# Scores and row maxima of attention from six part products in two partition strips

## What was changed

Of the nine part products the three smallest are dropped, so that six are left: 6 x 8 = 48 contraction rows, 51 with the three of the maximum. Heads 0 to 7 lie in partitions 0 to 50 and heads 8 to 15 in partitions 64 to 114. A stage takes two heads of each strip (0, 1 from the lower and 2, 3 from the upper), and its turns go 0, 2, 1, 3. The first maxima of the masked layers take two turns of two heads where one turn took four. The parts are written to DRAM with their repetitions, and loaded by two transfers for each half, and the maximum's rows by two transfers for each stage. The rows of the output weights are put in the new order of heads.

```diff
--- before.py
+++ after.py
@@ -20,8 +20,11 @@
 NG = H // HG
 VW = 32
 NPART = 3
-KROWS = NPART * NPART * HD
+Q_PARTS, K_PARTS = (0, 0, 0, 1, 1, 2), (0, 1, 2, 0, 1, 0)
+KROWS = len(Q_PARTS) * HD
 KAUG = KROWS + NPART
+STRIPS, STRIP = 2, 64
+HS = H // STRIPS
 LN_EPS = 1e-05
 E0, F0, TOP0 = 16, 512, 4
 E1, F1 = 8, 512
@@ -44,6 +47,20 @@
 HALVES = 2
 
 
+BY_TURNS = (0, 2, 1, 3)
+
+
+class Head:
+
+
+
+    def __init__(self, g, j):
+        strip, self.column = j // 2, g * (HG // STRIPS) + j % 2
+        self.index = strip * HS + self.column
+        lo = strip * STRIP
+        self.parts, self.scored = slice(lo, lo + KROWS), slice(lo, lo + KAUG)
+
+
 class Batch:
 
 
@@ -110,24 +127,24 @@
 def causal_score_blocks():
 
     w = [T - P * k for k in range(NT)]
-    first = [[(j, 0, 0)] for j in range(HG)]
-    second = [[(j, 1, 0), (j, 3, w[1])] for j in range(HG)]
+    first = [[(j, 0, 0)] for j in BY_TURNS]
+    second = [[(j, 1, 0), (j, 3, w[1])] for j in BY_TURNS]
     third = [[(2 * i, 2, 0), (2 * i + 1, 2, w[2])] for i in range(HG // 2)]
     return [first, second, third]
 
 
 def full_score_blocks():
-    return [[[(j, k, 0)] for j in range(HG)] for k in range(NT)]
+    return [[[(j, k, 0)] for j in BY_TURNS] for k in range(NT)]
 
 
 def causal_max_slots():
 
-    out = [(0, [0, 1, 2, 3]), (1, [0, 1]), (1, [2, 3])]
-    return out + [(q, [j]) for q in (2, 3) for j in range(HG)]
+    out = [(q, pair) for q in (0, 1) for pair in ([0, 1], [2, 3])]
+    return out + [(q, [j]) for q in (2, 3) for j in BY_TURNS]
 
 
 def full_max_slots():
-    return [(q, [j]) for q in range(NT) for j in range(HG)]
+    return [(q, [j]) for q in range(NT) for j in BY_TURNS]
 
 
 def build(nc, a, out, layers=(0, 1, 2, 3)):
@@ -185,7 +202,7 @@
                 flat = flat.bitcast(dt)
             if len(shape) == 2:
                 return flat
-            names = "abcd"[:len(shape) - 1]
+            names = "abcde"[:len(shape) - 1]
             return flat.rearrange(f"p ({' '.join(names)}) -> p {' '.join(names)}",
                                   **{k: s for k, s in zip(names[1:], shape[2:])})
 
@@ -244,8 +261,8 @@
             L.bq, L.bk = carve([P, 1]), carve([P, 1])
             L.bv = carve([P, D])
             L.spread_at = used[0]
-            L.Qx = [carve([P, H, T], BF16) for _ in range(copies)]
-            L.Kx = [carve([P, H, T], BF16) for _ in range(copies)]
+            L.Qx = [carve([P, HS, T], BF16) for _ in range(copies)]
+            L.Kx = [carve([P, HS, T], BF16) for _ in range(copies)]
             L.spread_end = used[0]
             L.probs = carve([P, p_ring, T])
             L.Vx = [carve([P, NT, H, VW]) for _ in range(copies)]
@@ -255,23 +272,23 @@
             L.ks = carve([P, NPART, T], BF16)
             L.mx = carve([P, 2, NT, HG])
             L.mr = carve([P, NT, HG])
-            L.nm = carve([P, 2, NT, NPART, HG], BF16)
+            L.nm = carve([P, 2, NT, STRIPS, NPART, HG // STRIPS], BF16)
             L.nmT = carve([NPART * HG, 2, T], BF16)
             L.oT = carve([P, T])
             L.rec = carve([P, NT, HG])
             L.att = carve([P, NT, D])
             L.attT = carve([P, T])
-            L.qd = nc.dram_tensor(f"q_parts{n}", [HD, NPART, H, T], BF16, kind="Internal").ap()
-            L.kd = nc.dram_tensor(f"k_parts{n}", [NPART, HD, H, T], BF16, kind="Internal").ap()
+            L.qd = nc.dram_tensor(f"q_parts{n}", [KROWS // HD, HD, H, T], BF16, kind="Internal").ap()
+            L.kd = nc.dram_tensor(f"k_parts{n}", [KROWS // HD, HD, H, T], BF16, kind="Internal").ap()
             common_signals(L, n, early, late, second)
             s = lambda name, k, before=0: signal(name, n, k, before)
             L.q1 = s("q_float", 1)
             L.qsplit = s("q_split", 3, 1)
             L.ksplit = s("k_split", 1)
-            L.stored = s("parts_stored", 16 * (1 + NPART), 1)
-            L.kx = [s(f"k_expanded{i}_", 16, 1) for i in range(HALVES)]
-            L.qx = [s(f"q_expanded{i}_", 16, 1) for i in range(HALVES)]
-            L.nmrow = s("max_rows_in", 16 * NG, 1)
+            L.stored = s("parts_stored", 16 * 2 * NPART, 1)
+            L.kx = [s(f"k_expanded{i}_", 16 * STRIPS, 1) for i in range(HALVES)]
+            L.qx = [s(f"q_expanded{i}_", 16 * STRIPS, 1) for i in range(HALVES)]
+            L.nmrow = s("max_rows_in", 16 * STRIPS * NG, 1)
             L.mx_full = s("max_scores_full", NG * L.mturns)
             L.mx_free = s("max_scores_free", NG * L.mturns, len(mx_banks))
             L.st_full = s("scores_full", NG * L.slots, 1)
@@ -456,36 +473,45 @@
                 sp.wait_ge(one.sem, one.at(b, 0))
                 settle(sp)
             sp.wait_ge(L.ksplit.sem, L.ksplit.at(b, 1))
-            sp.dma_start(L.kd.rearrange("j d h t -> (d h) j t"), L.ks[:]).then_inc(L.stored.sem, 16)
+            for q_part in range(NPART):
+                lo, hi = Q_PARTS.index(q_part), Q_PARTS.index(q_part) + Q_PARTS.count(q_part)
+                sp.dma_start(L.kd[lo:hi].rearrange("c d h t -> (d h) c t"),
+                             L.ks[:, 0:hi - lo, :]).then_inc(L.stored.sem, 16)
             sp.wait_ge(L.qsplit.sem, L.qsplit.at(b, 3))
-            for i in range(NPART):
-                sp.dma_start(L.qd[:, i, :, :], L.qs[:, i, :]).then_inc(L.stored.sem, 16)
+            for q_part in range(NPART):
+                lo, hi = Q_PARTS.index(q_part), Q_PARTS.index(q_part) + Q_PARTS.count(q_part)
+                sp.dma_start(L.qd[lo:hi].rearrange("c d h t -> (d h) c t"),
+                             L.qs[:, q_part:q_part + 1, :].to_broadcast([P, hi - lo, T])).then_inc(L.stored.sem, 16)
             sp.wait_ge(L.stored.sem, L.stored.at(b, L.stored.per_batch))
             settle(sp)
             if not first:
 
                 sp.wait_ge(L.st_full.sem, L.st_full.at(b, -(L.copies - 1) * L.st_full.per_batch))
-            k_rows = L.kd.rearrange("j d (o h) t -> (j d) o h t", o=1)
-            q_rows = L.qd.rearrange("d i (o h) t -> o (d i) h t", o=1)
+            k_rows, q_rows = [d.rearrange("c d h t -> (c d) h t") for d in (L.kd, L.qd)]
+            n = HS // HALVES
             for half in range(HALVES):
-                heads = slice(half * H // HALVES, (half + 1) * H // HALVES)
-                sp.dma_start(copy_of(L.Kx, b)[0:KROWS, heads, :], k_rows[:, :, heads, :].rearrange(
-                    "r o h t -> r o (h t)").to_broadcast([NPART * HD, NPART, H * T // HALVES])).then_inc(L.kx[half].sem, 16)
-                sp.dma_start(copy_of(L.Qx, b)[0:KROWS, heads, :], q_rows[:, :, heads, :].rearrange(
-                    "o r h t -> o r (h t)").to_broadcast([NPART, NPART * HD, H * T // HALVES])).then_inc(L.qx[half].sem, 16)
+                for strip in range(STRIPS):
+                    rows = slice(strip * STRIP, strip * STRIP + KROWS)
+                    to = slice(half * n, (half + 1) * n)
+                    heads = slice(strip * HS + half * n, strip * HS + (half + 1) * n)
+                    sp.dma_start(copy_of(L.Kx, b)[rows, to, :], k_rows[:, heads, :]).then_inc(L.kx[half].sem, 16)
+                    sp.dma_start(copy_of(L.Qx, b)[rows, to, :], q_rows[:, heads, :]).then_inc(L.qx[half].sem, 16)
 
         def store_max_rows(eng, L, b, g):
 
             eng.wait_ge(L.mx_free.sem, L.mx_free.at(b, (g + 1) * L.mturns))
-            eng.dma_start(copy_of(L.Qx, b)[KROWS:KAUG, g * HG:(g + 1) * HG, :],
-                          L.nmT[:, g % 2, :]).then_inc(L.nmrow.sem, 16)
+            each, n = NPART * HG // STRIPS, HG // STRIPS
+            for strip in range(STRIPS):
+                lo = strip * STRIP + KROWS
+                eng.dma_start(copy_of(L.Qx, b)[lo:lo + NPART, g * n:(g + 1) * n, :],
+                              L.nmT[strip * each:(strip + 1) * each, g % 2, :]).then_inc(L.nmrow.sem, 16)
 
 
         def pe_max(pe, L, b, g, i):
             if g % (NG // HALVES) == 0 and i == 0:
                 half = g * HALVES // NG
-                pe.wait_ge(L.kx[half].sem, L.kx[half].at(b, 16))
-                pe.wait_ge(L.qx[half].sem, L.qx[half].at(b, 16))
+                pe.wait_ge(L.kx[half].sem, L.kx[half].at(b, 16 * STRIPS))
+                pe.wait_ge(L.qx[half].sem, L.qx[half].at(b, 16 * STRIPS))
             Qx, Kx = copy_of(L.Qx, b), copy_of(L.Kx, b)
             n = g * L.mturns + i
             q, heads = L.maxes[i]
@@ -493,10 +519,11 @@
             mx = L.MX[n % len(L.MX)]
             pe.wait_ge(L.mx_free.sem, L.mx_free.at(b, n + 1 - len(L.MX)))
             for k, j in enumerate(heads):
-                h = g * HG + j
+                head = Head(g, j)
+                h = head.index
                 far = L.biased and q < 2
-                ins = pe.matmul(mx[:, k * w:(k + 1) * w], Qx[0:KROWS, h, q * P:(q + 1) * P],
-                                Kx[0:KROWS, h, 0:w], start=(k == 0 or not L.causal), stop=not (L.causal or far),
+                ins = pe.matmul(mx[:, k * w:(k + 1) * w], Qx[head.parts, head.column, q * P:(q + 1) * P],
```

(35 more changed lines are left out.)

## What the kernel has to compute

```python
# x: (8, 512, 128); 16 heads of 8 dims. The other layers' parts and the experts are left out.
def _L0_attn_ref(x, Wq, bq, ...):              # layer 0; layer 2 is the same with other weights
    q, k, v = proj(Wq, bq), proj(Wk, bk), proj(Wv, bv)       # (8, 16, 512, 8)
    scores = jnp.einsum('bhqd,bhkd->bhqk', qc, k) * scale
    scores = jnp.where(causal_mask[None, None], -jnp.inf, scores)
    m = jnp.max(scores, axis=-1, keepdims=True)
    p = jax.nn.softmax(scores - m, axis=-1)
    oc = jnp.einsum('bhqk,bhkd->bhqd', p, v)
    ...
    return out @ Wo.T + bo

def _L3_attn_ref(x, ...):                      # layer 3: no mask, a bias by distance
    energy = jnp.einsum('bhqd,bhkd->bhqk', q, k) + bias[None]
    att = jax.nn.softmax(energy / (scaling * temp), axis=-1)
    ...
```

## Where the time went without the edit

| | |
|---|---|
| time, median of 3 (lowest to highest) | 3729.46 us (3727.03 to 3731.29) |
| the profiled execution: its time, its span | 3739.43 us, 3737.6 us |
| mean granted TensorE clock (share of full speed) | 0.817 |
| TensorE matmul, weight load busy | 2800.9 us, 1728.1 us |
| VectorE, ScalarE, GpSimd busy | 1611.9, 1222.1, 575.1 us |
| maximum products (L498), score products (L569) | 516.6 us, 504.6 us |
| reductions to maxima (L522) | 762.7 us |

### Its profile

The page is one execution under the profiler, slowest core; times in us unless marked ns, Lnnn a source line. Parts: engine busy times, 40 slices in busy tenths (PEclk is TensorE's granted clock), DMA queues, the critical chain, the costliest instruction groups (busy, mean ns, idle before and its releaser), DMA issues. The chain is left out here.

```text
span 3737.6 us, 52150 instructions
## 1 busy us (share of the span) xinstructions
PE 2800.9 (75%) x16562; PEld 1728.1 (46%) x16562; DVE 1611.9 (43%) x4007; ACT 1222.1 (33%) x2249; POOL 575.1 (15%) x568
## 2 busy tenths in 40 slices
PE   3666666688883777767886677777765988888887
PEld 2333333367872455545675233333423444444443
DVE  3544445520002343334422455556634455555453
ACT  0222222244443222222221233334422444444443
POOL 4222222100002333333102111111110000000000
PEclk7777777799996777777988677777877899889998
DMA  3111111146662000000053111111101111110010
GB/s 100 46 47 46 47 46 49 50 143 194 195 191 70 17 15 18 18 18 14 4 168 126 47 48 44 44 45 39 39 28 44 31 35 39 38 36 24 21 35 26
DMA packets 114613, 213.33 MB, mean 57 GB/s; under 512 B 20729, under 2 KB 87218, under 8 KB 107442
## 3 DMA queue, kind: packets, MB, share of 16 engines
q1 hardware_dynamic: 102674, 187.87, 16.8%
q0 software_dynamic: 10240, 20.99, 1.9%
q10 hardware_dynamic: 1440, 1.18, 0.1%
HBM read 157.40 MB, written 51.40 MB: 56 GB/s over the span
## 5 line engine op out<-in xcount | busy, mean ns | idle before, releaser
L522 DVE TENSOR_REDUCE arena<-bank 128x1 f32<-128x512 f32 (+3 forms) x1216 | 762.7, 659 | 272.1 <-PE bank L512 100.6
L498 PE MATMUL bank<-arena 72*128 72x512 bf16 (+3 forms) x1536 | 516.6, 374 | 212.9 <-DVE arena L522 121.8
L591 ACT ACTIVATE arena<-bank 128x512 f32<-128x512 f32 x640 | 372.8, 596 | 763.0 <-PE bank L581 686.8
L569 PE MATMUL bank<-arena 75*128 75x512 bf16 (+3 forms) x1536 | 504.6, 374 | 17.4 <-DMA arena<-arena 9.6
L591 ACT ACTIVATE arena<-bank,arena 128x512 f32<-128x512 f32 x512 | 340.0, 687 | 431.8 <-PE bank L569 240.6
L498 PEld LDWEIGHTS bank<-arena 72*128 72x128 bf16 x1536 | 149.4, 106 | 479.2 <-DVE arena L522 277.1
L606 PE MATMUL bank<-arena 128*32 128x512 f32 (+3 forms) x3072 | 359.9, 567 | 4.4 <-ACT arena L591 4.2
L569 PEld LDWEIGHTS bank<-arena 75*128 75x128 bf16 x1536 | 154.0, 111 | 281.1 <-issue 176.4
L614 DVE COPY arena<-bank 128x512 f32<-128x512 f32 x96 | 66.4, 692 | 499.0 <-PE bank L606 394.3
L1016 POOL DMA_INDIRECT back_rows<-sorted_out,back_now x160 | 152.9, 955 | 578.5 <-DVE back_now L1004 533.1
L1704 PEld LDWEIGHTS bank<-arena 128*128 128x128 f32 x1280 | 187.6, 230 | 46.1 <-issue 43.3
(11 more groups left out here) (246 smaller groups left out, 3904.2 us busy)
## 6 DMA issues: line engine op xcount, KB each, us to landing
arena<-in_L_ffn_w SPq DMA_DIRECT2D x80, 578.0 KB, 4.0
arena<-k_parts SPq DMA_DIRECT2D x48, 576.0 KB
arena<-q_parts SPq DMA_DIRECT2D x48, 576.0 KB
arena<-in_L_ffn_w SPq DMA_DIRECT2D x24, 768.0 KB, 4.5
arena<-sorted_in SPq DMA_DIRECT2D x104, 128.0 KB, 2.4
sorted_out<-arena SPq DMA_DIRECT2D x104, 128.0 KB, 4.0
k_parts<-arena SPq DMA_DIRECT2D x24, 384.0 KB
q_parts<-arena SPq DMA_DIRECT2D x72, 128.0 KB
```

The costliest lines, as they stand in the source:

```text
L498: ins = pe.matmul(mx[:, k * w:(k + 1) * w], Qx[0:KROWS, h, q * P:(q + 1) * P], Kx[0:KROWS, h, 0:w], start=(k == 0 or not L.causal), stop=n ...
L522: dve.reduce_max(L.mx[:, g % 2, q, heads[0]:heads[-1] + 1], mx[:, 0:w * len(heads)].rearrange("p (j k) -> p j k", k=w), AX.X).then_inc(L.m ...
L569: ins = pe.matmul(st[:, c:c + w], Kx[0:KAUG, h, kb * P:(kb + 1) * P], Qx[0:KAUG, h, T - w:T], start=(c == 0), stop=not (L.causal or far), ...
L591: act.activation(L.probs[:, n % L.PR, 0:w], st[:, 0:w], ACT.Exp, scale=L.scale).then_inc(L.st_free.sem, 1)
```

## A guess before measuring

TensorE was taken as the busiest engine, though partly idle; 116 us (masked layers), 33 us (fourth layer) and 6 us (extra turn) made 155 us, rounded to 150 us added, giving 3880 us, between 3675 and 4030.

## Timing with the edit

The edit cost 19.2% of the run time.

The kernel after takes 4463.75 us (median of 10 runs, 4396.93 to 4501.12), the kernel before 3722.75 us in the same sessions. The ratio is 1.1917 with a 95% interval of 1.1869 to 1.1965: it is slower by 19%. Executions of after spread by over 2% among themselves: the ratio is taken from the faster ones (clock 0.692 to 0.707), so it lies a little under that of the medians, while the profile is of a slower one.

The account below looks back on a forecast made before the run.

Parts of the forecast that it names:

- a narrower contraction does not shorten a product: In TensorE's products, fewer contraction rows save no time because the columns stay; no gain was counted.
- TensorE paces the masked and the unmasked attention: In the attention layers TensorE was taken as busiest, though idle at times: 191.6 and 214.7 of 250 us busy.
- changing between strips and the whole array costs time, and more than overlap returns: On TensorE, 1408 changes cost 211 us in masked layers; in the fourth, 82 us stood against 49 us of overlap.
- The size of the gap, 0.15 us for in and out: Estimated TensorE cost of entering and leaving a strip together, from 0.10 us seen for entering before a 32-row product.
- The granted clock, left out of the sum: TensorE's granted clock had no term in the forecast; only added and overlapped time was summed.
- 149 us (116 and 33): Forecast cost of strip changes: 116 us in the masked layers, 33 us in the fourth layer after overlap.
- some 55% of the added work would land in the masked layers: Of 211 us added to TensorE in the masked layers, 116 us would become time, given the idle time there.
- overlap brings up to 49 us in the fourth layer: Neighbouring products in different strips overlap: 7 pairs per stage, 0.22 us each, 32 stages, 49 us at most.
- the added maximum turn costs about 6 us, and stores and transfers nothing: In masked layers one more maximum turn per stage adds about 6 us; doubled stores and halved expansions count nothing.
- The strongest way to the other side: Strip changes cost bf16 products nothing, the 0.10 us was the float load, fourth-layer overlap comes: 3685 us; faster overall 0.30.

## Afterwards

### Why the prediction was right in its direction and wrong in its size

The main cause lies between 68 and 64 rows, in products that stand among matmuls of 128 rows. With everything of the change but products of 65 and 68 rows, the kernel took 3730.41 us, 1.0003 times before; with 61 and 64 rows it took 4327.46 us, 1.1599 times. Those four rows are 597 us, 16 of the 19 per cent lost. Without them there is a gap of 0.11 us at each change between such a product and a mask (0.54 us from product to mask for 0.43, 0.22 us from mask to product for 0.11), and a lower granted clock (0.727 for 0.821). What TensorE does differently at 64 rows is not shown. The other 3% are the step from 64 to 51 rows (in one strip 1.1599 and 1.1889).

**That a narrower contraction does not shorten a product: right.** At half clock one of 512 columns is busy for 0.63 us with 75 and with 68 rows, for 0.60 us with 64 and for 0.61 us with 51.

**That TensorE paces the masked and the unmasked attention: right.** VectorE's and ScalarE's busy times moved by 36 and 13 us over the span, TensorE's by 903 us, and the time followed TensorE. Its busy share of the span went from 75% to 83%.

**That changing between strips and the whole array costs time, and more than overlap returns: right, but it takes no second strip.** The gap is in the trace: from a 512-column product to its mask 0.54 us for 0.43 at half clock, and 0.22 us for 0.11 from the mask to the next product; with one strip it is 0.54 and 0.22 us at 64 rows, and 0.43 and 0.11 us again at 68. What two strips returned by overlap cannot be told from nothing (1.1917 times before with two, 1.1889 with one).

**The size of the gap, 0.15 us for in and out: too small.** At half clock it is 0.11 + 0.11 = 0.22 us; at full clock, mask to product takes 0.16 us for 0.06, nearly the same in time. In the fourth layer, where float bias products stand between, those take 0.73 us to the next strip product for 0.42, so that a round trip there is about 0.4 us (0.31 back and 0.11 in).

**The granted clock, left out of the sum: the step that failed.** The prediction added gaps to the time of before and let the clock stay as it was, without a reason. But the mean clock fell from 0.817 to 0.692 in the profiles (the median of the executions behind the ratio is 0.699), and in layer 3 from 0.88 to 0.69. Matmuls that the change leaves alone became slower with it: the 1536 products of 512 columns that weight the values by the probabilities were busy for 245.3 us before and 335.8 us after. In the seven batches of three layers TensorE was busy for 737 us more. Worked out from busy time and clock, 271 to 343 us of that are the gaps at the old clock, less what overlap returned, and 394 to 466 us are the lower clock; the upper figure for the gaps goes with gaps that last equally long at both clocks, as the trace shows them. Carried to eight batches, with the 81% of the added busy time that became time (597 of 737 us), that is an estimate of 250 to 320 us for the gaps, where the forecast had 149 us (116 and 33), and of 365 to 430 us for the clock, where it had nothing.

Three runs changed what TensorE did, and the clock with it: with products of 65 and 68 rows the mean was 0.821; with score and maximum products paired before their masks, the third layer stood at 0.71, where after had 0.61 (0.63 with its heads in the order 0, 1, 2, 3), and the kernel took 1.1451 times before for 1.1917; with 64 rows in place of 51 in the same two strips the median clock was 0.726 for 0.699. How much of the fall is due to the gaps and how much to the smaller number of rows stays open: no run has products of at most 64 rows without changes to 128.

**That some 55% of the added work would land in the masked layers: too low.** In layer 2, TensorE's busy time grew by 238 us and the time by 199 us, which is 84%; in layer 0 it is 159 of 221 us, 72%. Waits for VectorE gave way less than assumed; idle time before the maximum products fell by 88 us in all.

**That overlap brings up to 49 us in the fourth layer: right that it happens; that it saves time is not shown.** Neighbours in different strips start 0.01 us apart. But kernels with one strip, where nothing overlaps, took as long as those with two: with 51 rows 1.1889 (1.1819 to 1.1960) against 1.1917 (1.1869 to 1.1965) times before, with 64 rows 1.1599 (1.1550 to 1.1647) against 1.1622 (1.1578 to 1.1666). After with its heads in the order 0, 1, 2, 3 took 1.1932. In one profile each with 64 rows, seven batches of layer 3 took 932.2 us with two strips and 951.6 us with one, but layers 0 and 2 together took 27 us more with two.

**That the added maximum turn costs about 6 us, and stores and transfers nothing: right as far as it can be told.** All of that, with products of 65 and 68 rows, took 1.0003 times before (0.9982 to 1.0025, about 8 us either way); the second strip's transfers alone, with 64 rows, cannot be told from none (1.1622 against 1.1599).

The strongest way to the other side was that the gap in the trace of before belonged to the float weight load, and bf16 products would change for nothing. The bf16 products show the gap by themselves, 0.11 us each way at half clock.

### What to carry to other kernels

Price a matmul with a small contraction by its neighbours. Here, where matmuls of 128 rows stood before and after it, rows of zeros in one operand that lifted it from 64 to 68 rows (61 to 65 in the maxima) cost no time in the product (0.43 us for 512 columns at half clock with 68 rows as with 75) and saved the gaps, and 4327 us became 3730 us. Strips did not pay in any run here; the nearest to it was to put products of different strips side by side and their masks behind them, which brought 1.1917 down to 1.1451. When a change adds gaps on the engine that paces the kernel, look at the granted clock of each stage before summing: here the lower clock cost about as much time as the gaps, or more, by the estimates above (365 to 430 us, and 250 to 320 us).

### What was not expected of the hardware

- 64 against 68 rows, with the same matmuls, columns and order: 4327 us against 3730 us.
- The gap hardly depends on the clock: 0.11 us at half clock (0.22 for 0.11 from mask to product), 0.10 us at full clock (0.16 for 0.06).
- With as many changes, filling the products from 51 to 64 rows (zeros in one operand, ones in the other) saved about 3%, and the median clock was 0.727 for 0.707 with one strip.
- In this stretch of after TensorE is busy all the time and the granted clock is 0.50; 20 us later it is 1.00 (window and its length; busy us and count of PE, PEld, DVE, ACT, POOL; PEclk; DMA share; GB/s).

```profile
2502.00:2504.00 2.00, 2.00 (x7) 0.46 (x6) 0.69 (x1) 0.68 (x1) 0.00 (x0) 0.50 0.00 0
...
2522.00:2524.00 2.00, 0.84 (x12) 0.36 (x12) 1.29 (x6) 0.55 (x1) 0.00 (x0) 1.00 0.13 33
```

The clock rose at about 2521 us (0.50 from 2519 to 2520 us, 0.55 in the next, 1.00 from 2521 to 2522), after a run of matmuls of 65 and 128 rows (2515.37 to 2520.63). The busy share of the profile counts the gaps as busy (2.00 of 2.00 us in the first window), and so did not show what was lost.
